# TensorE's list reordered around the step boundary in a gated cross-attention and FFN kernel

### Which function is being tuned?

```
q, k, v = layernorm(x) @ wq.T + bq, ctx @ wk.T + bk, ctx @ wv.T + bv     # split into 16 heads
attn    = softmax(q @ k.T / 4) @ v
x       = x + tanh(g_xattn) * (attn @ dense.T + bd)
h       = gelu(bitlinear(layernorm(x), w1, b1))                          # w quantized by mean(|w|)
x       = x + tanh(g_ffn) * bitlinear(h, w2, b2)                         # rmsnorm and 127 / max(|.|) inside
```

### What was edited?

Half of a batch's K (`Kn`) is computed a step earlier, in the last unit. K1, xT and Q stand one or two units sooner, V's first two thirds in units 5 and 6 instead of at the end, and the dense product of a batch in unit 1 of the next step. The transposed maxima go to the third score bank instead of ps_m. The 16 score tiles are spread over units 1 to 10, five of their maxima stand in VectorE's chain of scales instead of three, and `y` comes ahead of cnT.

```diff
-        K0_AT, XT_AT, K1_AT, Q_AT = 3, 3, 4, 4
-        P0_AT, STEPS_AT, P1_AT = 5, 5, 8
-        Q1T_AT, H0_AT, H1_AT, Q2T_AT, V0_AT, V1_AT = 6, 7, 8, 10, 11, 11
+        K_AT, XT_AT, Q_AT = 1, 2, 3
+        P0_AT, STEPS_AT, P1_AT = 4, 6, 8
+        V0_AT, V1_AT, Q1T_AT, H0_AT, H1_AT, Q2T_AT = 5, 6, 6, 7, 8, 9
-        HEADS_BY = [0, 0, 0, 1, 3, 3, 5, 7, 10, 10, 10, 13, 16]
-        EARLY, QUIET = 3, 3
+        HEADS_BY = [0, 0, 1, 2, 3, 5, 6, 7, 9, 11, 13, 16, 16]
+        EARLY, QUIET = 5, 3
...
+                self.ahead = -1 <= n and n + 3 < NB
-                    ("K0", kqv), ("K1", kqv and not attn), ("xT", kqv), ("K1", kqv and attn), ("Q", kqv),
-                    ("q1T", up), ("h0", up), ("h1", up), ("q2T", down), ("mT", maxs), ("V01", maxs),
-                    ("rawT", attn), ("V2", maxs), ("cnT", attn), ("y", down), ("dense", attn)] if there]
+                    ("K0", kqv and not attn), ("K1", kqv), ("xT", kqv), ("Q", kqv), ("V01", maxs),
+                    ("q1T", up), ("h0", up), ("h1", up), ("q2T", down), ("Kn", self.ahead and attn), ("V2", maxs),
+                    ("Kn", self.ahead and not attn), ("rawT", attn), ("y", down), ("cnT", attn), ("dense", attn)]
+                    if there]
...
 # ScalarE, step: after the units, ahead of raw and of the weights' magnitudes
+                if st.ahead:
+                    k_evict(b + 3, st, "Kn")
                 if st.attn:
...
 # VectorE, step
-                for job, after in (("h0", HEADS_BY[H0_AT + 1]), ("h1", HEADS_BY[H1_AT + 1]), ("", NH)):
+                for job, after in (("V01", HEADS_BY[V1_AT + 1]), ("h0", HEADS_BY[H0_AT + 1]),
+                                   ("h1", HEADS_BY[H1_AT + 1]), ("", NH)):
...
                     mT_evict(b + 1, st)
-                    values(b + 1, st, "V01")
+                    if not st.attn:
+                        values(b + 1, st, "V01")
+                    values(b + 1, st, "V2")
...
 # TensorE, scores_q and mT
+                    if s == 2:
+                        wait(pe, nm_moved, b)
-                ps = take(pe, st, "mT")
...
 # TensorE, step
                     if st.attn:
                         scores_k(b, u)
+                    if u == 1 and st.attn and step_before(st).attn:
+                        dense(b - 1, step_before(st))
+                    if st.kqv and u == K_AT:
+                        if not st.attn:
+                            keys(b + 2, st, "K0")
+                        keys(b + 2, st, "K1")
...
                         scores_q(b + 1, HEADS_BY[u], HEADS_BY[u + 1])
+                        if u == V0_AT:
+                            values(b + 1, st, 0)
+                        if u == V1_AT:
+                            values(b + 1, st, 1)
+                    if st.ahead and st.attn and u == UNITS - 1:
+                        keys(b + 3, st, "Kn")
                     if st.attn and u > 0:
                         mix(b, u - 1, st)
...
                 if st.attn:
                     mix(b, UNITS - 1, st)
-                if st.maxs and V1_AT == UNITS:
+                if st.maxs and not st.attn:
+                    values(b + 1, st, 0)
                     values(b + 1, st, 1)
-                if st.maxs and not st.attn:
                     scores_q(b + 1, 0, NH)
                 if st.maxs:
                     mT(b + 1, st)
+                    values(b + 1, st, 2)
+                if st.ahead and not st.attn:
+                    keys(b + 3, st, "Kn")
                 if st.attn:
                     rawT(b, st)
-                if st.maxs:
-                    values(b + 1, st, 2)
-                if st.attn:
-                    cnT_(b, st)
                 if st.down:
                     down_mm(st)
                 if st.attn:
+                    cnT_(b, st)
+                if st.attn and not st.maxs:
                     dense(b, st)
                 if b == -2:
                     pe.wait_ge(s_wvd, 16)
                 if b == -1:
                     pe.wait_ge(consts, 2)
                     pe.wait_ge(w_abs, 2)
                     MM(ps_o[:, 0:2], ones[:, :], wsum[:, :], start=True, stop=True).then_inc(w_sum, 1)
```

More of the change, by code:

```diff
@@ L161, in build @@
         ps_m = [pb(f"ps_m{n}", [P, 512]) for n in range(2)]
+        ps_nm = ps_s[:, 2, :].bitcast(BF16)[0:MR * NH, 0:LQ]
         s_x = sem("s_x")
@@ L200, in build @@
         nm_ready = sem("nm_ready")
+        nm_turned = sem("nm_turned")
+        nm_moved = sem("nm_moved")
         max_loaded = ring("max_loaded")
@@ L258, in before @@
                 return (self.base + self.names.index(name)) // 2
-            def step_before(self):
-                return (self.base - 1) % 2, (self.base - 1) // 2 + 1
         STEPS, at = [], 0
@@ L271, in wait, with step_before @@
                 eng.wait_ge(s, value)
+        def step_before(st):
+            return STEPS[st.n + 1]
         def take(eng, st, name):
@@ L321, in maxima @@
             def maxima(b, st):
-                sp.wait_ge(free[st.bank("mT")], st.before("mT") + 1)
+                sp.wait_ge(nm_moved, b + 1)
                 sp.dma_start(stk_q[TR:TR + MR, b % RING, :, 0:LQ], nmT[:, :]).then_inc(max_loaded[b % RING], 16)
@@ L449, in _, with k_evict @@
             act.sem_inc(raw_done, 1)
-            def k_evict(b, st, c):
-                ps = given(act, st, f"K{c}")
+            def k_evict(b, st, name):
+                ps = given(act, st, name)
+                c = 1 if name == "K1" else 0
                 if c == 0:
@@ L456, in k_evict @@
                 nc.scalar.activation(kqf[:, c * LK:(c + 1) * LK], ps[:, 0:LK], ACT.Identity,
-                                     bias=col_sb[:, 0, c:c + 1]).then_inc(free[st.bank(f"K{c}")], 1)
+                                     bias=col_sb[:, 0, c:c + 1]).then_inc(free[st.bank(name)], 1)
             def q_evict(b, st):
@@ L474, in part0 @@
                 act.wait_ge(free[st.bank("K1")], st.before("K1") + 1)
+                first, name = (step_before(st), "Kn") if st.attn else (st, "K0")
+                act.wait_ge(free[first.bank(name)], first.before(name) + 1)
                 before = b - 1
@@ L526, in step @@
                         exps(b, u)
-                    for half, at_ in enumerate((K0_AT, K1_AT if st.attn else K0_AT)):
-                        if st.kqv and u == at_:
-                            k_evict(b + 2, st, half)
+                    if st.kqv and u == K_AT:
+                        if not st.attn:
+                            k_evict(b + 2, st, "K0")
+                        k_evict(b + 2, st, "K1")
                     if st.kqv and u == XT_AT:
@@ L623, in mT_evict @@
             def mT_evict(b, st):
-                ps = given(dv, st, "mT")
+                dv.wait_ge(nm_turned, b + 1)
                 before = b - 1
@@ L628, in mT_evict @@
                     dv.wait_ge(max_loaded[before % RING], 16 * (before // RING + 1))
-                V.tensor_copy(nmT[:, :], ps.bitcast(BF16)[0:MR * NH, 0:LQ]).then_inc(free[st.bank("mT")], 1)
+                V.tensor_copy(nmT[:, :], ps_nm).then_inc(nm_moved, 1)
             def values(b, st, name):
@@ L762, in step @@
                     done = after
-                    if job in st.names:
+                    if job == "V01" and st.maxs and st.attn:
+                        values(b + 1, st, job)
+                    elif job in ("h0", "h1") and st.up:
                         hidden(st, int(job[1]))
@@ L767, in step @@
                     mT_evict(b + 1, st)
-                    values(b + 1, st, "V01")
+                    if not st.attn:
+                        values(b + 1, st, "V01")
+                    values(b + 1, st, "V2")
                 if st.attn:
                     normalize(b, st)
-                if st.maxs:
-                    values(b + 1, st, "V2")
-                if st.attn:
                     ps = given(dv, st, "cnT")
@@ L776, in step @@
                                   ).then_inc(free[st.bank("cnT")], 1)
+                if st.down and st.attn:
+                    result(b - 2, st)
                 if st.up:
                     largest(b - 1)
-                if st.down and st.attn:
-                    result(b - 2, st)
                 if st.attn:
@@ L808, in xT, with keys @@
                 last.then_inc(full[st.bank("xT")], 1)
-            def keys(b, st, half):
-                ps = take(pe, st, f"K{half}")
+            def keys(b, st, name):
+                ps = take(pe, st, name)
+                half = 1 if name == "K1" else 0
                 if half == 0:
@@ L816, in keys @@
                               start=(c == 0), stop=(c == CH - 1))
-                last.then_inc(full[st.bank(f"K{half}")], 1)
+                last.then_inc(full[st.bank(name)], 1)
             def queries(b, st):
@@ L850, in mT @@
             def mT(b, st):
-                ps = take(pe, st, "mT")
                 pe.wait_ge(nm_ready, b + 1)
```

(17 more changed lines are left out.)

### Where does the old version spend its time?

One profiled execution on the slowest core, in us unless ns is written; L12 is line 12 of the kernel. 1 busy time (PEld: TensorE's weight loads), 2 busy tenths in 40 slices (PEclk: granted clock), 3 DMA queues, 4 the chain that ended last, 5 costly groups with the idle time before them and its releaser, 6 DMA issues.

```text
span 247.9 us, 4756 instructions
## 1 busy us (share of the span) xinstructions
PE 184.4 (74%) x1778; PEld 111.5 (45%) x1786; DVE 157.0 (63%) x457; ACT 135.3 (55%) x227; POOL 76.6 (31%) x66
## 2 busy tenths in 40 slices
PE   0095695899889959887988889798878988552403
PEld 0043531654556536455646556564553554330202
DVE  0080359447878786779687877877698866364340
ACT  0033453238146495958686785959585488732411
POOL 8803357526514301621170144016213002113010
PEclk9999555579999999999999999999997999975555
DMA  5932699404420630352053216103500000000000
GB/s 155 273 141 57 186 335 249 120 0 113 134 60 20 193 95 0 84 164 80 0 139 108 80 35 171 49 12 109 136 17 3 0 1 22 3 17 0 0 17 17
DMA packets 17969, 21.04 MB, mean 85 GB/s; under 512 B 2266, under 2 KB 16154, under 8 KB 17690
## 3 DMA queue, kind: packets, MB, share of 16 engines
q1 hardware_dynamic: 17946, 20.74, 29.9%
HBM read 7.84 MB, written 0.82 MB: 35 GB/s over the span
## 4 chain that ended last, share of the span: by engine, by line
PE 48%; ACT 15%; issue 15%; DVE 14%; DMA 5%; POOL 1%; POOLq 0%; SPq 0%; ACTq 0%; DVEq 0%
PE ps_o L884 10%; PE ps_m L835 7%; PE ps_m L815 7%; PE ps_t L865 6%; PE ps_s L847 5%; DVE mx L614 5%; DMA x_sb<-x 4%; PE ps_m L825 3%; PE ps_m L926 3%; ACT L506 3%; ACT pr L490 3%; ACT hg L506 2%; ACT parts L478 2%; PE ps_m L934 1%; PE ps_m L941 1%
## 5 line engine op out<-in xcount | busy, mean ns | idle before, releaser
L614 DVE TENSOR_REDUCE mx<-ps_s 100x1 f32<-100x361 f32 x128 | 60.6, 526 | 20.5 <-PE ps_s L847 20.4
L490 ACT ACTIVATE pr<-ps_t 128x400 f32<-128x400 f32 (+1 forms) x96 | 46.6, 501 | 28.8 <-PE ps_t L865 28.2
L884 PE MATMUL ps_o<-pr,va 128*32 128x100 f32 (+1 forms) x768 | 37.1, 266 | 10.6 <-ACT pr L490 10.6
L847 PE MATMUL ps_s<-stk_k,stk_q 96*128 96x361 bf16 x128 | 35.2, 350 | 1.3 <-DVE mx L614 1.1
L815 PE MATMUL ps_m<-ctx_sb,w_sb 128*128 128x361 f32 x64 | 26.4, 546 | 12.7 <-DMA w_sb<-wT 12.7
L865 PE MATMUL ps_t<-stk_q,stk_k 98*128 98x100 bf16 x384 | 32.8, 213 | 0.5 <-DMA stk_q<-nmT 0.5
L884 PEld LDWEIGHTS ps_o<-pr,va 128*32 128x32 f32 (+1 forms) x768 | 15.6, 109 | 30.1 <-issue 20.6
L407 POOL TENSOR_TENSOR xb<-x,b2g 100x256 f32<-100x256 f32 x8 | 5.9, 737 | 74.5 <-DVE mvf L666 74.5
L865 PEld LDWEIGHTS ps_t<-stk_q,stk_k 98*128 98x128 bf16 x384 | 22.0, 100 | 13.8 <-issue 5.9
L835 PE MATMUL ps_m<-w_sb,ctx_sb 128*128 128x256 f32 (+1 forms) x96 | 27.1, 423 | 1.0 <-ACT kqf L462 0.7
L386 POOL TENSOR_TENSOR res<-kqf,parts 128x978 f32<-128x978 f32 x8 | 16.5, 2058 | 28.1 <-ACT parts L478 28.1
(11 more groups left out here) (94 smaller groups left out, 278.5 us busy)
## 6 DMA issues: line engine op xcount, KB each, us to landing
stk_k<-parts SPq DMA_DIRECT2D x48, 180.5 KB, 2.9
stk_q<-parts SPq DMA_DIRECT2D x48, 64.0 KB, 2.4
ctx_sb<-ctxT SPq DMA_DIRECT2D x8, 361.0 KB, 3.1
w_sb<-w1T SPq DMA_DIRECT2D x1, 1024.0 KB, 5.2
w_sb<-w2T SPq DMA_DIRECT2D x1, 1024.0 KB, 7.8
row_sb<-rows SPq DMA_DIRECT2D x1, 897.0 KB, 12.3
x_sb<-x SPq DMA_DIRECT2D x1, 800.0 KB
out<-yo SPq DMA_DIRECT2D x8, 100.0 KB
```

The lines of the kernel that those rows point to most:

```text
L490: nc.scalar.activation(pr[0:KEYS[c], u % 3, :], ps_t[0:KEYS[c], u % 2, 0:G * LQ], ACT.Exp, scale=SCALE).then_inc(exp_done, 1)
L614: V.reduce_max(mx[:, s:s + 1], ps_s[0:LQ, s % 3, 0:LK], AX_X).then_inc(s_read, 1)
L847: MM(ps_s[:, s % 3, 0:LK], stk_q[0:TR, b % RING, s, :], stk_k[0:TR, b % RING, s, :], start=True, stop=True).then_inc(s_full, 1)
L884: last = MM(ps_o[32 * j:32 * j + 32, g * LQ:(g + 1) * LQ], va[0:KEYS[c], b % 2, c, g * G + j, :], pr[0:KEYS[c], u % 3, j * LQ:(j + 1) * LQ ...
```

### How fast was the old version?

| | |
|---|---|
| median of 3 runs | 251.96 us |
| the profiled execution's own time, and its span | 249.76 us, 247.9 us |
| TensorE matmul busy | 184.4 us (74%) |
| VectorE, ScalarE, GpSimd busy | 157.0 (63%), 135.3 (55%), 76.6 us (31%) |
| chain that ended last, by engine | PE 48%, ACT 15%, issue 15%, DVE 14%, DMA 5% |
| raw (line 547), first and eighth start | 65.1 and 214.9 us |

### Faster or slower?

New time over old: 0.9597, so faster.

The changed kernel took 242.2 us, the median of four runs (241.02 to 247.7), against 251.53 us for the kernel before, the median of four; the ratio is 0.9597, with a 95% interval of 0.9503 to 0.9692. The profiled execution took 241.87 us and its span is 240.1 us, 7.8 us shorter. The forecast was 251.5 us, between 246.5 and 257.0.

The account below looks back on a forecast made before the run. The prediction took TensorE as the bound in the steady steps, busy 18.82 of 21.40 us. From 251.96 us it took 7 us for the steps and added 6.7 us for the start: about 251.5 us, range 246.5 to 257.0.

Parts of the forecast that it names:

- the place: Step boundary: V's last third fills TensorE's 0.69 us wait for the mixed result's copy, half a K its 1.10 us wait.
- the gain of a step: Steady steps: 1.8 us of TensorE waits less 0.7 us for VectorE, so 1.1 us; -7 us over six or seven steps.
- VectorE's order in itself: Maxima ahead of V, hidden halves and scales in VectorE's list; eating the whole gain gives 257 us or more; slower chance 0.25.
- the 0.7 us: Unit 10 of a steady step: given back because the last three score tiles wait there for the busy VectorE.
- the late start: Step -1: ScalarE copies batch 2's half K before the magnitudes, delaying TensorE's first transposed scores from 45.88 to 52.5, +6.7 us.
- the period itself: Steady steps: a period of 21.40 us, TensorE busy for 18.82, falling to about 20.3 us.
- the prediction's faster rival: Steady steps: VectorE keeps up, the period falls to 19.6 us, 12 us off, total 246.5; chance of over 2% faster 0.23.

### Why was the prediction wrong?

The measured gain has one main cause: products of TensorE were moved to where TensorE waited for other engines. In a steady period of 22.77 us it had been idle for 2.59 us, and after the change for 0.84 us of 20.85, while its busy time hardly changed (20.19 and 20.00 us). The seven intervals between steps of attention became 11.57 us shorter in all. Against this the start came 4.89 us later, and 1.12 us more came from the tail, the time behind the last step of attention.

- Right: the place. The prediction named TensorE's wait for the copy of the mixed result (0.69 us) and its wait for the next step's first exponentials (1.10 us), and both are gone after.
- Wrong, the step that failed: the gain of a step, forecast as these 1.8 us less 0.7 that VectorE's longer list would give back, so 1.1 us, and 7 us in all. It was 1.92 us in the steady steps and 11.57 us in all. VectorE does take something back, but at another place than the one named: TensorE waits 0.49 us for VectorE's result ahead of the dense product, while the weight loads of the last score tiles, where the prediction looked for it, wait 0.49 us for maxima instead of 0.31. The sum put a third wait at nothing: in the middle of a step TensorE had waited 0.48 us for exponentials, and that wait is gone too. So the parts are -0.69 - 1.10 - 0.48 + 0.49 us of waits and -0.19 us of busy time, -1.97 us against the measured -1.92. That the idle time fell by 1.75 us, nearly the 1.79 us that the prediction had listed, is chance: the wait that it missed and the one that came new cancel out. Which part of the change ended the third wait stays open; with K1, xT, Q and ScalarE's first split at their old places it did not come back.
- VectorE's order in itself: it is busy for 17.29 us of the 20.85, and with three maxima instead of five in its chain of scales the period was 20.85 us again. So the two more maxima cost nothing as long as V's first two thirds stand where the change put them.
- What stood in place of the 0.7 us: V's first two thirds, which the prediction gave no worth, had the largest one. With them alone put at the end of the step again, the period grew by 3.3 us or more and the kernel took 262.83 us: TensorE waited 1.50 us for the FFN's quantized rows, V's work came on top in the rest of the period (2.04 us), and 1.2 us went with a lower granted clock. But this figure belongs to a chain through ScalarE, VectorE and GpSimd to the quantized rows that the change itself had made longer, by two maxima. With V put back and three maxima in the chain, as the kernel before has it, that wait was gone, the clock stayed at 1.00, and V's place was worth 1.27 us (a period of 22.12 against 20.85). In the kernel before TensorE did not wait for these rows either: the chain did not bind there, and the gain over it is that of the filled waits.
- Right in kind, too large: the late start. ScalarE copies a half of K that TensorE makes at the end of its list, and only then makes the weights' magnitudes, for which TensorE waits (4.73 us in the trace). The prediction said +6.7 us; the first transposed scores came 5.85 us later (45.88 to 51.73), since the half K began 0.6 us sooner than reckoned and took 2.08 us instead of 2.74, and the first step of attention won 1 us of it back. With the magnitudes alone put first, the first scores came at 45.24 us and the kernel took 238.4 us.
- Mis-sized: the period itself. The prediction took 21.40 us, which is the mean of seven intervals; the last one is short (15.46 us), and the steady ones were 22.77. The gain was 2.72 us in the one step that has no half K left to make, since a step earlier had made it.
- Not foreseen: the tail, 1.12 us. All of it lies ahead of the transposition of the last batch's quantized rows, which begins 12.00 us behind the start of the last copy of the mixed result before and 10.82 us after. In the first 5 us of this the granted clock was 0.68 before and 1.00 after. With the FFN's last product put back behind the transposition of the normalized rows, and the clock at 1.00, the tail was 0.6 us longer. With dense put back, or the old spread of the maxima, the clock there was 0.63 and 0.64 and the tail 1.2 us longer, though neither run changes the work of the tail. So both the order and the clock are at work there, in shares that these runs don't separate; the change did not aim at the clock, and that part is luck.

For the steps alone the prediction's faster rival, 12 us off if VectorE kept up, was nearly right. The time fell below the range, 246.5 us, because the start cost 1.8 us less than reckoned and the tail gave 1.1 us.

The other parts are worth less, each put back alone: the place of K1 and Q 1.06 us a period, half of K made a step ahead 0.45, dense in the next step 0.42, the spread of the maxima (with three in the chain) 0.40, and the FFN's last product ahead of the transposition of the normalized rows 0.20. With V's they add up to more than 1.92 us, so they are not independent: what one leaves open another fills. Three parts were not put back alone: V's last third in the first wait, the transposed maxima in the third score bank, and VectorE's FFN result ahead of the largest hidden value.

What stays open: the 0.49 us that TensorE still waits for VectorE ahead of dense. Dense behind the half K made the period 0.41 us longer, because VectorE's residual and the normalized rows then came later.

### What carries over to other kernels?

Cut a period at the instructions where a chain of other engines meets the busiest one, and measure each piece. A product costs less in a piece where the busiest engine waits for such a chain: V's two thirds cost 2.04 us in the one piece, and in the other 0.77 us with a short chain and nothing with a long one. Read a period between equal marks in the middle of the run, not as a mean that includes the first and last steps. When idle time falls by about what was forecast, go through the waits one by one, since a missed one and a new one can cancel out. When a product is computed a step ahead, look at what its copy is queued before in the very first step: here one copy's place in ScalarE's list was worth 3.2 to 3.5 us of the total.

### What did the hardware show?

TensorE's clock fell after a short wait. With V's first two thirds put back, its wait of 1.50 us was followed by 1.30 us at full clock and then 3.70 us at a granted clock of 0.54 (the lower of its two levels, 1.2 GHz, for nearly all of it), in which it was busy without a break, and a unit's transposed scores took 0.54 us instead of 0.34. The windows of these, with the clock, 1.00 and 0.54, in the third column from the right:

```profile
156.00:157.30 1.30, 1.14 (x17) 0.73 (x19) 0.68 (x2) 0.73 (x2) 1.30 (x1) 1.00 0.89 266
157.30:161.00 3.70, 3.70 (x28) 1.57 (x30) 2.86 (x6) 1.91 (x3) 3.08 (x3) 0.54 0.24 61
```

In every steady period of that run the clock fell behind this wait. That the wait alone brings it down is not shown: with K1, xT and Q put back as well, the same wait took 1.7 us, and the stretch behind it had a clock of 0.84 in one period and of 1.00 in the next two.

ScalarE's change from exponentials to gelu, and the one back, took 1.28 us each, and with the squares moved behind the exponentials they ran without another table load. The Trainium skill, "ScalarE activation tables: per-element evaluation and per-set limits", section "What a function is on this engine", gives 1283 ns between functions of different sets; the trace agrees.
